# One semaphore per gather, and matmuls that wait chunk by chunk, in a graph network's edge sweeps

## The edit

Before, the four gathers into a buffer all add to one semaphore of that buffer, and TensorE waits once for all four before its matmuls. After it, each of the 4 x 4 gathers in flight has a semaphore of its own, and TensorE waits before the matmul of each chunk for that chunk's gather alone. So that the semaphores suffice, the marks, which are only incremented and never waited for, are made once for all stages rather than anew in each.

```diff
@@ Memory.__init__
+        self.marks = [ctx.enter_context(nc.semaphore(f"mark_{e}")) for e in ("a", "d", "pe", "p", "s")]
@@ sweep
-        names = ("idx_landed", "emb_landed", "rows_landed")
-        idx_landed, emb_landed, rows_landed = (sems(nc, ctx, *(f"{tag}{n}{u}" for u in range(SLOTS))) for n in names)
-        (sel_ready, ..., chain, mask_ready,
-         mark_d, mark_pe, mark_p, mark_s) = sems(...)
+        idx_landed, emb_landed = (sems(nc, ctx, *(f"{tag}{n}{u}" for u in range(SLOTS))) for n in ("idx_landed", "emb_landed"))
+
+        chunk_landed = [sems(nc, ctx, *(f"{tag}rows_landed{u}_{j}" for j in range(J))) for u in range(SLOTS)]
+
+        (sel_ready, ..., chain,
+         mask_ready) = sems(...)
+        mark_a, mark_d, mark_pe, mark_p, mark_s = m.marks
@@ gpsimd
                 for j in range(J):
                     pool.indirect_dma_start(out=m.rows[:, u, j, :], out_offset=None, in_=table,
                                             in_offset=bass.IndirectOffsetOnAxis(ap=m.idx[:, u, j:j + 1], axis=0),
-                                            bounds_check=N - 1, oob_is_err=False).then_inc(rows_landed[u], 16)
+                                            bounds_check=N - 1, oob_is_err=False).then_inc(chunk_landed[u][j], 16)
@@ tensor
                 if at(t, *padding):
                     pe.wait_ge(idx_landed[u], 16 * n + 16)
                     pe.sem_inc(mark_pe, 1)
-                else:
-                    pe.wait_ge(rows_landed[u], 16 * J * (f + 1))
                 pe.wait_ge(sel_ready, g + 1)
                 pe.wait_ge(sums_sb, g + SLOTS - 1)
                 pe.sem_inc(mark_pe, 1)
                 for j in range(J):
+                    if not at(t, *padding):
+                        pe.wait_ge(chunk_landed[u][j], 16 * f + 16)
                     sel = m.sel0[:, b, j, :] if first else m.sel[:, b, j, :, :].rearrange("p c n -> p (c n)")
                     last = nc.tensor.matmul(sums[b], sel, m.rows[:, u, j, :], start=(j == 0), stop=(j == J - 1))
                 last.then_inc(sums_ready, 1)
@@ prepare, second_product, between, output
-        ..., mark_a, mark_d, mark_pe, mark_p, mark_s = sems(...)
+        mark_a, mark_d, mark_pe, mark_p, mark_s = m.marks
```

More of the change, by code:

```diff
@@ L228, in prepare @@
         (constants, small_in, early_in, rel_in, table_in, made, col_ready, spread, moments, inverse, tail, var_ready, std_ready,
-         factors, h_ready, xh_ready, hT_ready, hT_sb, g_ready, g_sb, gT_ready, addend, mark_a, mark_d, mark_pe,
-         mark_p, mark_s) = sems(nc, ctx, *("n_" + n for n in (
+         factors, h_ready, xh_ready, hT_ready, hT_sb, g_ready, g_sb, gT_ready, addend) = sems(nc, ctx, *("n_" + n for n in (
              "constants", "small_in", "early_in", "rel_in", "table_in", "made", "col_ready", "spread",
              "moments", "inverse", "tail", "var_ready", "std_ready", "factors", "h_ready", "xh_ready", "hT_ready", "hT_sb",
-             "g_ready", "g_sb", "gT_ready", "addend", "mark_a", "mark_d", "mark_pe", "mark_p", "mark_s")))
+             "g_ready", "g_sb", "gT_ready", "addend")))
+        mark_a, mark_d, mark_pe, mark_p, mark_s = m.marks
         block = ctx.enter_context(nc.Block())
@@ L521, in sweep @@
     with ctx:
-        names = ("idx_landed", "emb_landed", "rows_landed")
-        idx_landed, emb_landed, rows_landed = (sems(nc, ctx, *(f"{tag}{n}{u}" for u in range(SLOTS))) for n in names)
-        (sel_ready, sums_ready, sums_sb, sumsT_ready, added, hid_ready, hid_sb, rad_ready, rad_sb, chain, mask_ready,
-         mark_d, mark_pe, mark_p, mark_s) = sems(nc, ctx, *(tag + n for n in (
+        idx_landed, emb_landed = (sems(nc, ctx, *(f"{tag}{n}{u}" for u in range(SLOTS))) for n in ("idx_landed", "emb_landed"))
+        chunk_landed = [sems(nc, ctx, *(f"{tag}rows_landed{u}_{j}" for j in range(J))) for u in range(SLOTS)]
+        (sel_ready, sums_ready, sums_sb, sumsT_ready, added, hid_ready, hid_sb, rad_ready, rad_sb, chain,
+         mask_ready) = sems(nc, ctx, *(tag + n for n in (
              "sel_ready", "sums_ready", "sums_sb", "sumsT_ready", "added", "hid_ready", "hid_sb", "rad_ready",
-             "rad_sb", "chain", "mask_ready", "mark_d", "mark_pe", "mark_p", "mark_s")))
+             "rad_sb", "chain", "mask_ready")))
+        mark_a, mark_d, mark_pe, mark_p, mark_s = m.marks
         block = ctx.enter_context(nc.Block())
@@ L730, in second_product @@
          deg_floor, deg_root, deg_ready, scale_ready, var1, std1,
-         var2, std2, mark_d, mark_pe) = sems(nc, ctx, *("p_" + n for n in (
+         var2, std2) = sems(nc, ctx, *("p_" + n for n in (
              "relu_ready", "mm_ready", "out_sb", "stats_done", "chain", "deg_moved", "norm_early", "norm_late",
              "w2_in", "xh_in", "deg_floor", "deg_root", "deg_ready",
-             "scale_ready", "var1", "std1", "var2", "std2", "mark_d", "mark_pe")))
+             "scale_ready", "var1", "std1", "var2", "std2")))
+        mark_a, mark_d, mark_pe, mark_p, mark_s = m.marks
         block = ctx.enter_context(nc.Block())
@@ L850, in between @@
         x2_out, h2_out = (sems(nc, ctx, *(f"b_{n}{u}" for u in range(4))) for n in ("x2_out", "h2_out"))
-        (relu_ready, turned, x2_ready, var_ready, std_ready, factors, h2_ready, moments, inverse, mark_pe, mark_a, mark_d, mark_s) = sems(nc, ctx, *("b_" + n for n in (
-             "relu", "turned", "x2", "var", "std", "factors", "h2", "moments", "inverse", "mark_pe", "mark_a", "mark_d", "mark_s")))
+        (relu_ready, turned, x2_ready, var_ready, std_ready, factors, h2_ready, moments, inverse) = sems(nc, ctx, *("b_" + n for n in (
+             "relu", "turned", "x2", "var", "std", "factors", "h2", "moments", "inverse")))
+        mark_a, mark_d, mark_pe, mark_p, mark_s = m.marks
         block = ctx.enter_context(nc.Block())
@@ L968, in output @@
         out_s = sems(nc, ctx, "o_out0", "o_out1")
-        staged, mm_ready, y_ready, mark_a, mark_pe, mark_p = sems(
-            nc, ctx, "o_staged", "o_mm", "o_y", "o_mark_a", "o_mark_pe", "o_mark_p")
+        staged, mm_ready, y_ready = sems(nc, ctx, "o_staged", "o_mm", "o_y")
+        mark_a, mark_d, mark_pe, mark_p, mark_s = m.marks
         block = ctx.enter_context(nc.Block())
```

## What the kernel has to compute

```python
# layer 0 (plain aggregation, then two products with batch norms)
h = relu(layernorm(x))
msgs = edge_vals[:, None] * h[edge_src]
agg = segment_sum(msgs, edge_dst, N)
y = agg + eps_weight * h
y = relu(batchnorm(y @ w1.T)); y = batchnorm((y @ w2.T) * n_norm); x = x + relu(y) + h
# layer 1 (angular messages with a radial weight)
src = relu(layernorm(x))[edge_src]
s0, s1 = src[:, :64], src[:, 64:].reshape(-1, 64, 3)
a0, a1 = edge_attr[:, 0:1], edge_attr[:, 1:4]
out0 = alpha * ((s0 * a0) @ w_00_0 + einsum('eim,em,io->eo', s1, a1, w_11_0) / sqrt(3))
out1 = alpha * (einsum('ei,io,em->eom', s0, w_01_1, a1) + einsum('eim,io->eom', s1 * a0, w_10_1))
msg_rad = silu(edge_len_emb @ fc_w1 / sqrt(10)) * SILU_NORM @ fc_w2 / 8
agg = segment_sum(concat(out0, out1) * msg_rad, edge_dst, N) / 4
```

## Where the time went without the edit

| | |
|---|---|
| time, median of 2 runs | 4561.6 us (4558.93 to 4564.26) |
| span of the profiled execution | 4567.0 us |
| own time of the profiled execution | none on record beside its span |
| mean granted TensorE clock | 0.800 |
| busy, TensorE matmul (PE) | 3366.3 us, 74% |
| busy, TensorE weight load (PEld) | 2137.4 us, 47% |
| busy, GpSimd (POOL) | 3330.4 us, 73% |
| busy, VectorE (DVE) | 1171.0 us, 26% |
| busy, ScalarE (ACT) | 807.0 us, 18% |

### Its profile

One profiled execution on the slowest core, in us unless ns is written; L12 is line 12 of the kernel. 1 busy time (PEld: TensorE's weight loads), 2 busy tenths in 40 slices (PEclk: granted clock), 3 DMA queues, 4 the chain that ended last, 5 costly groups with the idle time before them and its releaser, 6 DMA issues. The chain is left out here.

```text
span 4567.0 us, 68000 instructions
## 1 busy us (share of the span) xinstructions
PE 3366.3 (74%) x14850; PEld 2137.4 (47%) x14850; DVE 1171.0 (26%) x3772; ACT 807.0 (18%) x2028; POOL 3330.4 (73%) x3299
## 2 busy tenths in 40 slices
PE   6888888888888888888746666666666666666667
PEld 5444444444444444444424444444444444444446
DVE  6111111111111111111452222222222222222222
ACT  5122222222222222122250000000000000000003
POOL 3777777777777777777247777777777777777773
PEclk9778787888787877877757788887887788877878
DMA  7333333333333333333443333333333333333334
GB/s 235 105 105 106 105 105 105 105 105 105 105 104 106 104 105 105 105 105 105 130 144 100 99 100 100 100 100 99 101 100 100 100 100 100 100 99 100 100 99 145
DMA packets 344086, 495.73 MB, mean 109 GB/s; under 512 B 176360, under 2 KB 237521, under 8 KB 343939
## 3 DMA queue, kind: packets, MB, share of 16 engines
q0 software_dynamic: 156720, 429.18, 32.4%
q1 hardware_dynamic: 187348, 66.35, 5.8%
HBM read 462.58 MB, written 32.67 MB: 108 GB/s over the span
## 5 line engine op out<-in xcount | busy, mean ns | idle before, releaser
L569 POOL DMA_INDIRECT rows<-h_tab,idx x1612 | 1632.2, 1013 | 497.0 <-issue 480.9
L569 POOL DMA_INDIRECT rows<-g_tab,idx x1612 | 1610.4, 999 | 493.8 <-issue 483.1
L596 PE MATMUL bank<-rows,sel 128*128 128x256 f32 x3232 | 1127.3, 511 | 472.2 <-DMA rows<-h_tab,idx 468.9
L596 PE MATMUL bank<-rows,big 128*32 128x256 f32 x3232 | 1098.0, 502 | 301.8 <-DMA rows<-g_tab,idx 289.9
L596 PEld LDWEIGHTS bank<-rows,sel 128*128 128x128 f32 x3232 | 793.9, 257 | 694.8 <-issue 554.0
L596 PEld LDWEIGHTS bank<-rows,big 128*32 128x32 f32 x3232 | 413.2, 138 | 804.1 <-issue 671.5
L622 PE MATMUL bank<-ident,agg_sb 128*128 128x128 f32 x1616 | 272.3, 294 | 274.5 <-ACT agg_sb L642 274.5
L641 ACT ACTIVATE agg_sb<-bank 128x64 f32<-128x64 f32 x404 | 90.1, 223 | 1934.5 <-PE bank L596 1934.5
L684 DVE TENSOR_TENSOR coef<-big,bank 128x16 f32 x404 | 69.3, 171 | 1322.8 <-PE bank L603 1293.1
L622 PEld LDWEIGHTS bank<-ident,agg_sb 128*128 128x128 f32 x1616 | 181.1, 148 | 471.3 <-issue 471.3
L695 DVE TENSOR_TENSOR big<-big,bank 128x32 f32 x404 | 76.2, 189 | 1231.4 <-PE bank L622 1212.5
(11 more groups left out here) (102 smaller groups left out, 1533.4 us busy)
## 6 DMA issues: line engine op xcount, KB each, us to landing
rows<-g_tab,idx POOLq DMA_INDIRECT x1612
rows<-h_tab,idx POOLq DMA_INDIRECT x1612, 2.8
idx<-in_idx_rows SPq DMA_DIRECT2D x808, 2.0 KB, 1.8
big<-in_emb_rows SPq DMA_DIRECT2D x404, 20.0 KB
xh_tab<-rows SPq DMA_DIRECT2D x25, 256.0 KB, 2.3
g_tab<-rows SPq DMA_DIRECT2D x25, 256.0 KB, 2.5
big<-xh_tab SPq DMA_DIRECT2D x5, 1280.0 KB, 13.8
x_tab<-rows SPq DMA_DIRECT2D x25, 256.0 KB, 2.2
```

The source lines that it names most:

```text
L569: pool.indirect_dma_start(out=m.rows[:, u, j, :], out_offset=None, in_=table, in_offset=bass.IndirectOffsetOnAxis(ap=m.idx[:, u, j:j + 1], ...
L596: last = nc.tensor.matmul(sums[b], sel, m.rows[:, u, j, :], start=(j == 0), stop=(j == J - 1))
```

## A guess before measuring

The prediction took GpSimd, issuing the gathers, to bound both sweeps. From 4561.6 us it took about 3 us for the sweeps' exposed ends, with nothing added for semaphores or marks, giving 4559 us, range 4548 to 4570.

## On the chip

Slower: a run takes 0.9% more time than it did.

The kernel takes 4605.4 us (4605.08 to 4605.68, 2 runs) where the kernel before takes 4561.6 us. The ratio is 1.009 with a 95% interval of 1.0073 to 1.0107: slower by 44 us, or 1%, which is more than the runs scatter. The profiled execution itself took 4605.1 us, with a span of 4603.4 us against 4567.0 us.

The account below looks back on a forecast made before the run.

Parts of the forecast that it names:

- GpSimd's gathers are the bound: Both edge sweeps: GpSimd busy plus idle fills 4233 of 4567 us, 5.2 to 5.3 us per superblock, and stays unchanged.
- nobody needs the sums earlier: Second sweep: GpSimd's index load behind the sums waited only 15.5 us in 2000 us, at most 0.3 us each.
- The sums were forecast to come 1.5 to 2.7 us earlier: Each superblock: three chunks multiply while the last is gathered, so sums come some 1.5 to 2.7 us earlier.
- the rival of a TensorE that becomes the bound: Second sweep: three more waits, slow matmuls, 5.8 against 5.3 us per superblock, adding 200 us; slower by over 2%: 0.04.
- the added semaphores and the shared marks cost nothing: Whole kernel: extra semaphores and shared marks were forecast to have no cost that could be found on the path.
- the gain at the exposed ends of the sweeps: End of each sweep: three chunks of matmuls, at most 2.7 us, leave the path twice, so up to 5 us gained.
- the sum took a gather's cost as fixed: Both sweeps: gathers of 0.999 and 1.013 us keep number, order and operands, so the sum changes only by about 3 us.

## Review

### Why the prediction was wrong

The prediction was 4559 us, 4548 to 4570, and no change. Measured were 4605.4 us against 4561.6 us, 35 us above the range. The forecast also gave 0.95 to a time within 2% of before, and 1% it was; but that came about by luck, since the forecast knew of no cost at all and the one that appeared happened to be small.

**The main cause.** In the second sweep VectorE multiplies a 0/1 mask by coefficients, 128x512 fp32 with both inputs in SBUF, in 0.69 us. An indirect gather of GpSimd that starts while this multiply runs, 0.05 us or more behind the multiply's start, ends about 0.9 us after the multiply does, and takes up to 1.52 us instead of 1.00. GpSimd issues gathers without a break and bounds the sweep, so each such meeting lengthens it. The change made the meetings more frequent, from 50 of 394 multiplies to 176 of 393, at a mean price of about 0.32 us in both kernels (55.7 us in all, 15.9 before). The gathers of the second sweep went from 1632.2 to 1670.4 us busy and the sweep from 2122.1 to 2160.7 us. With the mask in PSUM, so that the multiply has one input in SBUF, the kernel with the change took 4545.5 us and the kernel without it 4546.8 us: the difference of 44 us was gone, and both were faster than either original. The granted TensorE clock is not the cause: it was 0.787 after the change and 0.788 in the kernel with the same semaphores and one wait for all four gathers, which took 4564.2 us.

**Right: GpSimd's gathers are the bound, and nobody needs the sums earlier.** The sums were forecast to come 1.5 to 2.7 us earlier, and from the start of a superblock's last gather to their copy they came 1.5 to 3.0 us earlier (quartiles 5.10 and 6.64 us before, 3.55 and 3.67 after). GpSimd waited only 1.2 us for its indices in 2000 us of the second sweep after the change. TensorE kept waiting for gathers and did not fall behind, so the rival of a TensorE that becomes the bound, which had been priced at 4760 us, did not occur. With the four waits put back ahead of the matmuls and all 16 semaphores kept, the kernel took 4564.2 us, ratio 1.0004 (0.9994 to 1.0013); the added semaphores and the shared marks cost nothing that this interval can show, as forecast.

**Not shown: the gain at the exposed ends of the sweeps.** Up to 5 us were forecast. From the last gather of the first sweep to the first of the second the trace has 1.3 us less, and from the last gather to the end 3.6 us less. But the traces of all kernels scatter as much: from the last gather to the end it took 77.5 to 81.4 us in four kernels that wait once for all gathers and 77.0 to 80.9 us in four that wait chunk by chunk, and between the sweeps' gathers 150.9 to 152.7 us and 149.6 to 151.9 us.

**The step that failed: the sum took a gather's cost as fixed.** It reckoned 0.999 and 1.013 us per gather, said that the change leaves the gathers' number, order and operands as they are, and let their time stay too. But the second figure was itself an average of gathers at 0.998 us and some that VectorE had held up, and after the change it was 1.036 us. The same instruction cost 14 ns more in the second sweep than in the first, which is 22 us in 1612 gathers, and the line's answer had a median of 998 and a maximum of 1519 ns. That difference, read at the time, would have asked who holds a gather up and whether the change moves it. The change moves it directly: VectorE's multiply stands behind TensorE's sums in VectorE's order, so sums that nobody needs earlier still decide when the multiply runs. Its way to a slower kernel, a TensorE that falls behind, was not this one: that the kernel got slower came from the gathers themselves.

**Why it got worse and not better.** Before, TensorE did all eight matmul instructions after the last gather had landed, at a pace that was 1.97 us for one superblock and 3.62 us for another. The time from the start of a superblock's last gather to the copy of its sums had quartiles of 5.10 and 6.64 us, a spread wider than the 1.3 us between gathers, so the multiply's place among them was scattered. After it, only the last chunk's matmul follows, and the quartiles are 3.55 and 3.67 us. The multiply then comes most often at two places behind the start of a superblock's last gather: 146 of 394 at 6.4 to 6.6 us, of which 98 stand just ahead of a gather, and 126 at 6.8 to 7.0 us, of which 26 do. Where the gathers go on at 1.3 us, one starts at 5 x 1.3 = 6.5 us, and a multiply a little ahead of that holds it up.

That it is the moment and not the work was shown by delays. One spare copy of the sums on ScalarE in each superblock, ahead of the one that VectorE's chain waits for, about 0.27 us of delay, brought the kernel with the change from 4605.4 to 4557.8 us; three brought it back to 4608.2 us. Two of them in the kernel without the change made that one slower, 4585.1 us, ratio 1.0052 (1.0035 to 1.0068). The sizes were forecast less well than the signs: one copy was expected at 4570 to 4590 us, and two in the kernel without the change at 4598 us. These forecasts shifted the recorded starts of the multiply and left the gathers where they had been; that this is the reason was not tested.

The Trainium skill, on the page "SBUF — State Buffer" in its section "Who interferes with whom", says that a VectorE instruction with two SBUF inputs contends with a GpSimd instruction that reads SBUF, through a read interface that the two share. This case's runs agree, if a gather counts as reading SBUF for its indices: with two SBUF inputs the mean stretch of the gather behind was 316 ns, with one it was 0.6 ns. The same section says that a `tensor_tensor` was not seen to stall a DMA issued by GpSimd, and infers as the reason that making descriptors needs the write interface, while a `tensor_tensor` takes only the read interface. For these indirect gathers, whose indices lie in SBUF, the measurement differs, and it decides: a `tensor_tensor` with both inputs in SBUF held them up by as much as 0.52 us (1.518 - 0.998).

**What stays open.** Between the medians lie 43.8 us and between the two profiled spans 36.4 us, of which 38.6 us are the second sweep, 2.9 us the part ahead of the first gather and -5.1 us the rest. The two differ because the profiled execution of the kernel before was longer than its timed ones: its span alone is 4567.0 us, where those took 4558.9 and 4564.3 us. In later comparisons its executions lay between 4556.7 and 4569.8 us, so differences of a few us are not explained. That reading the indices is what needs the shared interface was not isolated. The first sweep was not tried with anything changed, but the traces say why it stays nearly unharmed. Its two selection operations on VectorE also have both inputs in SBUF and hold gathers up by the same rule (operation's end less gather's start less 0.13 us). At 0.29 us each they can do so by no more than 0.12 us, which made 2.0 us in 33 meetings before and 2.1 us in 41 after.

### What to carry to other kernels

When the bounding engine is GpSimd issuing gathers, compare the mean of a gather with its median and with the same instruction in other stages; a surplus means that someone holds it up, and every change that moves VectorE's work moves that surplus. Take the cause away, here by putting one of the multiply's two inputs in PSUM (0.3 to 0.4% faster than the kernel before, and the same with and without the change), before judging any change of synchronisation, since otherwise its result is a matter of phase: one kernel went from 4605 to 4558 to 4608 us by nothing but spare copies. Waiting in finer pieces gained nothing here, where GpSimd did not wait for the result, and it can turn a scattered delay into a steady one that always meets the same neighbour.

### What the runs showed of the hardware

- An indirect gather issued by GpSimd (128 rows of 1 KB, 998 ns alone) that starts while VectorE runs a 0.69 us `tensor_tensor` with both inputs in SBUF, 0.05 us or more behind its start, ended some 0.9 us after the multiply did: its stretch was the multiply's end less the gather's start less 0.13 us, at most 0.52 us. A gather that had started before the multiply lost nothing.
- Closer together the two change roles: where the multiply started between 0.04 us before and 0.03 us behind the start of a gather (126 cases in the six traces with the mask in SBUF), the gather kept its time to within 18 ns and the multiply took up to 764 ns instead of 692. With the mask in PSUM it took 690 to 693 ns there too.
- A shorter operation holds a gather up less: behind the comparisons and multiplies of 0.29 us with both inputs in SBUF the stretch was at most 0.12 us.
- The same multiply with one input in PSUM and one in SBUF took 691 ns, no longer than with both in SBUF, and did not hold up the gather behind it (0.6 ns on average in 107 cases).
- VectorE itself lost little in these meetings: its multiply was 695 ns on average before, 698 ns after the change, and 691 ns with the mask in PSUM.
